# Fetching a block's keys and values with one 2 MB transfer instead of two of 1 MB, in a perceiver's second attention pass

## The chip, the cores and the metric

The kernel runs on one core of one Trainium2 chip. The metric is the device time of one execution, in microseconds (us). The program is written by hand, engine by engine: each engine has its own list of instructions and its own waits on semaphores, and no scheduler changes the order.

## The reference

The reference is a two-layer perceiver: 128 latent tokens of 512 features pass through a cross attention over 12,544 context rows, an attention with a state-space layer, a ternary feed-forward layer, then in the second layer another cross attention over the same context, a latent attention and a mixture of experts. The change touches only the second cross attention. Cut to what matters (`_qdq` rounds to 8 bits and back):

```python
def _L1_xattn_ref(x, cond, wq, bq, wkv, bkv, wp, bp):      # x: 128 tokens, cond: 12544 rows
    q = _qdq(x) @ _qdq(wq).T + bq
    kv = cond @ wkv.T + bkv
    k, v = jnp.split(kv, 2, axis=-1)
    ...                                                    # 16 heads of 32
    attn = jax.nn.softmax(jnp.einsum('bnhd,bmhd->bhnm', q, k) * scale, axis=-1)
    o = jnp.einsum('bhnm,bmhd->bnhd', attn, v).reshape(B, N, C)
    return _qdq(o) @ _qdq(wp).T + bp
```

## The kernel before, in words

The 12,544 context rows are cut into 25 blocks of 512 rows (`BLOCKS`, the last has 256), and a block into 4 tiles of 128 rows (98 tiles, `NT`). The second cross attention goes over them twice.

The first pass computes keys and values and, with them, only the maximum of the scores of each head. Values of the first 19 blocks (`FILLED_BLOCKS`) are computed earlier, tile by tile, in the gaps of the layers ahead. All keys and values go out to DRAM (`k_spill`, `v_spill`; `spill_keys` and `spill_values`, L387 to L395).

The second pass reads them back, block by block, into two buffers each (even and odd blocks), and does the softmax and the weighted sum with the maxima known. For a tile T TensorE does `turned_scores(T)` (L904: 4 matmuls of L912 with the maxima and 16 of L917 with the keys) into PSUM; ScalarE takes the exponentials (`weights`, L1351 to L1355); VectorE adds them up (L1747); and TensorE does `weigh(T)` (L921: 16 matmuls of L929 with the values). The profile counts an fp32 matmul of L917 or L929 twice, so a tile is 4 + 32 + 32 matmul records and as many weight loads. TensorE's order is `turned_scores(0)`, and then for each T `turned_scores(T + 1)`, `weigh(T)`.

All transfers of this pass are issued by SyncE's queue (SP), in one written order, `fetch(b)` for each block. Two semaphores tell SP when a buffer is free: `st_done` counts tiles whose scores are done, `pv_done` tiles whose values are summed. Keys of block b (L405) are fetched when the last tile of block b - 2 has its scores; then SP waits for that tile's `weigh` and fetches the values (L410). Behind some fetches SP issues weights for the next layer: four loads ahead of block 2 (`qa5`, `kva`, `qbn`, `qbp`), three behind block 3 (`rows5`, `ropes`, `kbk`), `kbv` behind block 5, and a quarter of `wo` (L445, 1 MB) behind blocks 7, 9, 11 and 13. TensorE waits for the keys ahead of the first scores of a block (L907) and for the values ahead of its first `weigh` (L924).

Of the kernel before, what the change touches and what calls it, by code (L numbers as in the profile page):

```python
# [23 lines left out]
F32 = mybir.dt.float32  # L24
# [7 lines left out]
P = 128  # L32
D = 512
# [14 lines left out]
KB = 512  # L48
BLOCKS = (LK + KB - 1) // KB
# [3 lines left out]
KEYS = [min(KB, LK - b * KB) for b in range(BLOCKS)]  # L53
TILES = [n // P for n in KEYS]
# [8 lines left out]
             kb=26496, s=32256, pT=21888, ocT=23936, ohT=28288)  # L63
# [3 lines left out]
FFN_W = dict(w1=10240, w2=15872, w3=0)  # L67
FFN_T = dict(e=22016, h=23424)
L1X_W = dict(raw_k=35584, wq=8192, wpT=42752, wp=44800, rows=46848, raw=(10240, 12288))
L1X_T = dict(wqT=8192, k=(0, 2048), v=(4096, 6144), kb=(8192, 10240), vb=(12288, 14336), p=(16384, 18432),  # L70
             oT=22528, sum=20480, qT=23808, mx=23040)
L1X_K = dict(h=(14336, 16384), l=(18432, 20480), qh=8192, ql=8704)
L1X_R = dict(kh=25344, kl=27392, vh=38528, vl=40576, ch=(29440, 31488), cl=(33536, 35584), mrow=24320, ones=24832,
# [5 lines left out]
             p=29440, v=27392, pT=25344, o=29440, rows=47872, ropes=48384, ident=48640)  # L79
# [54 lines left out]
def build(nc, A, out):  # L134
    with ExitStack() as st:
# [3 lines left out]
        def sem(name):  # L139
            return st.enter_context(nc.semaphore(name))  # L140
# [49 lines left out]
        def R(off, *shape, rows=P):  # L190
            n = 1
            for s in shape:
                n *= s
            v = big[0:rows, off:off + n]
            if len(shape) == 1:
                return v
            names = "abcd"[:len(shape)]
            return v.rearrange(f"p ({' '.join(names)}) -> p {' '.join(names)}",
                               **dict(zip(names, shape)))
# [5 lines left out]
        ctx_raw = [R(o, 4, KC, P) for o in L1X_W["raw"]]  # L205
        k_new = [R(o, 4, KB) for o in L1X_T["k"]]
        v_new = [R(o, 4, D) for o in L1X_T["v"]]
        k_old = [R(o, 4, KB) for o in L1X_T["kb"]]
        v_old = [R(o, 4, D) for o in L1X_T["vb"]]
        p_T = [R(o, 4, 512) for o in L1X_T["p"]]  # L210
        p_sum = R(L1X_T["sum"], 4, 512)
        qT = R(L1X_T["qT"], 4, P)
        peak = R(L1X_T["mx"], BLOCKS, H)
        k_spill = nc.dram_tensor("k_spill", (BLOCKS, P, 4, KB), F32).ap()
        v_spill = nc.dram_tensor("v_spill", (BLOCKS, P, 4, D), F32).ap()
        pe_s = Steps(sem("pe_steps"), PE_STEPS)
        act_s = Steps(sem("act_steps"), ACT_STEPS)
        dve_s = Steps(sem("dve_steps"), DVE_STEPS)
# [31 lines left out]
        key_upper = sem("key_upper_written")  # L250
        key_split = sem("key_split")
        max_done = sem("block_max_done")
        k_back = [sem("keys_loaded_even"), sem("keys_loaded_odd")]
        v_back = [sem("values_loaded_even"), sem("values_loaded_odd")]
        st_done = sem("turned_scores_done")
        exp_done = sem("weights_done")
        pv_done = sem("values_summed")
# [25 lines left out]
        def values_spilled_by(b):  # L283
            return sum(c % 2 == b % 2 for c in range(FILLED_BLOCKS, b + 1))
# [5 lines left out]
        first_t = [4 * b for b in range(BLOCKS)]  # L290
# [22 lines left out]
        def _(sp):  # L313
# [81 lines left out]
                sp.dma_start(v_spill[b, :, 0:nt, :], v_new[b % 2][:, 0:nt, :]).then_inc(v_spilled[b % 2], 16)  # L395

            def fetch(b):
                n, nt = KEYS[b], TILES[b]
                if b < 2:
                    sp.wait_ge(s_done, 4 * BLOCKS)  # L400
                    sp.wait_ge(ctx_split, BLOCKS)
                else:
                    sp.wait_ge(st_done, first_t[b - 1])
                sp.wait_ge(k_spilled[b % 2], 16 * (b // 2 + 1))
                sp.dma_start(k_old[b % 2][:, :, 0:n], k_spill[b, :, :, 0:n]).then_inc(k_back[b % 2], 16)  # L405
                if b >= 2:
                    sp.wait_ge(pv_done, first_t[b - 1])
                if b >= FILLED_BLOCKS:
                    sp.wait_ge(v_spilled[b % 2], 16 * values_spilled_by(b))
                sp.dma_start(v_old[b % 2][:, 0:nt, :], v_spill[b, :, 0:nt, :]).then_inc(v_back[b % 2], 16)  # L410

            for b in range(BLOCKS):
                if b + 2 < BLOCKS:
# [3 lines left out]
                if FILLED_BLOCKS <= b < BLOCKS - 2:  # L417
                    spill_values(b)
            fetch(0)
            fetch(1)  # L420
            spill_values(BLOCKS - 2)
            spill_values(BLOCKS - 1)
# [6 lines left out]
            for b in range(2, BLOCKS):  # L429
                fetch(b)  # L430
                if b == 3:
                    sp.wait_ge(*dve_s["xm4"])
                    sp.dma_start(R(L1A_T["rows"], D), A["rows5"].broadcast_to([P, D])).then_inc(L["l1a_k"], 16)
                    load(R(L1A_T["ropes"], 256), "ropes", "l1a_k")
                    load(R(w["kbk"], 2048), "kbk", "l1a_k")
                if b == 5:
                    load(R(w["kbv"], 2048), "kbv", "l1a_k")
                if b in (7, 9, 11, 13):
                    if b == 7:
                        sp.wait_ge(s_done, 4 * BLOCKS)  # L440
                        for odd in range(2):
                            sp.wait_ge(k_spilled[odd], 16 * ((BLOCKS + 1 - odd) // 2))
                            sp.wait_ge(v_spilled[odd], 16 * values_spilled_by(BLOCKS - 1 - (BLOCKS - 1 - odd) % 2))
                    o = 2048 * ((b - 7) // 2)
                    sp.dma_start(R(w["wo"] + o, 2048), A["wo5"][:, o:o + 2048]).then_inc(L["l1a_o"], 16)  # L445
# [132 lines left out]
        def _(pe):  # L578
# [137 lines left out]
            for b in range(NB):  # L716
                o = pk[:, b // 4, (b % 4) * WK:(b % 4 + 1) * WK]
# [12 lines left out]
            pT, kb = R(t["pT"], NB, P, rows=WK), R(t["kb"], NB, P, rows=WK)  # L730
# [56 lines left out]
            v = R(t["v"], D)  # L787
# [116 lines left out]
            def turned_scores(T):  # L904
                b, kt = T // 4, T % 4
                if kt == 0:
                    pe.wait_ge(k_back[b % 2], 16 * (b // 2 + 1))  # L907
                if T >= 1:
                    pe.wait_ge(exp_done, 2 * T - 1)
                for j in range(4):  # L910
                    r = slice(32 * j, 32 * j + 32)
                    mm(pk[:, (4 * T + j) % 7, :], ones_r[r, :], neg_max_rows[r, :], start=True, stop=False,  # L912
                       skip_group_check=True)
                for g in range(4):
                    for j in range(4):
                        r = slice(32 * j, 32 * j + 32)
                        m = mm(pk[:, (4 * T + j) % 7, g * P:(g + 1) * P], k_old[b % 2][r, g, kt * P:(kt + 1) * P],  # L917
                               qT[r, g, :], start=False, stop=(g == 3), skip_group_check=True)
                m.then_inc(st_done, 1)

            def weigh(T):  # L921
                b, kt = T // 4, T % 4
                if kt == 0:
                    pe.wait_ge(v_back[b % 2], 16 * (b // 2 + 1))  # L924
                pe.wait_ge(exp_done, 2 * T + 2)
                for g in range(4):
                    for j in range(4):
                        h = 4 * g + j
                        m = mm(pk[32 * j:32 * j + 32, 7, g * P:(g + 1) * P], v_old[b % 2][:, kt, 32 * h:32 * h + 32],  # L929
                           p_T[T % 2][:, j, g * P:(g + 1) * P], start=(T == 0 and g == 0), stop=(T == NT - 1),  # L930
                           skip_group_check=True)
                m.then_inc(pv_done, 1)
# [49 lines left out]
            pe.wait_ge(*act_s["wpT4"])  # L982
            pe.wait_ge(*dve_s["m4"])
            turned_scores(0)
            for T in range(NT):
                if T + 1 < NT:
                    turned_scores(T + 1)
                weigh(T)
# [78 lines left out]
            v, pT = R(t["v"], H, P), R(t["pT"], H, P)  # L1067
# [953 lines left out]
```

## Time and profile before

| | us |
|---|---|
| three timed runs | 1322.26, 1325.61, 1326.28 (median 1325.61) |
| the profiled execution | 1321.75 |
| its span, first to last instruction | 1319.8 |
| of that, the second pass (866.4 to 1125.8) | 259.4 |

The profile shows one execution. Its span plus 1.95 us around it is its time. Times within the span count from its first instruction. "Idle before" is time in which an engine did nothing ahead of an instruction, with what ended it; "issue" means that the profile shows nothing that the instruction waited for.

### The profile page before, as it was taken

Reading aid. Unit: us, or ns where it says so; the run is one execution under the profiler, and the core shown is the slowest. Engines: PE = TensorE matmul, PEld = TensorE weight load, DVE = VectorE, ACT = ScalarE, POOL = GpSimd, SP = SyncE. Lnnn points to the kernel's source line nnn. Section 1 sums busy time; section 2 is a strip of 40 time slices with the busy share of each in tenths; the row PEclk is TensorE's granted clock in tenths of the full one; section 3 lists DMA queues with packets and bytes.
Section 4 is the critical chain, followed back from the end, with each engine's and each line's share of the span. In section 5 each row is a group of like instructions: output and inputs, shape, how many; then the busy total and the mean of one; then the engine's idle time right before and its main releaser. Section 6 shows DMA issues by size and latency. Waiting matters only on the chain.

```text
span 1319.8 us, 27736 instructions
## 1 busy us (share of the span) xinstructions
PE 1216.2 (92%) x12351; PEld 915.1 (69%) x12351; DVE 788.1 (60%) x613; ACT 581.5 (44%) x828; POOL 409.4 (31%) x235
## 2 busy tenths in 40 slices
PE   6999999999899999999999999888989999697876
PEld 6877788777777666676767777667878788484411
DVE  1533869699952667665654334557989999433311
ACT  0231544766552444444444333156768778012100
POOL 5321214777723555666665324100000000000000
PEclk9999998999999999999999999999999999798998
DMA  9487534555534333333442331197767654375897
GB/s 351 180 317 312 212 136 133 164 177 183 180 129 151 128 128 128 128 128 128 152 150 82 142 130 67 46 391 284 259 244 268 214 197 160 116 283 193 337 409 300
DMA packets 61655, 257.92 MB, mean 195 GB/s; under 512 B 7312, under 2 KB 8976, under 8 KB 43616
## 3 DMA queue, kind: packets, MB, share of 16 engines
q1 hardware_dynamic: 54480, 242.18, 50.1%
q10 hardware_dynamic: 6048, 11.01, 2.4%
q0 software_dynamic: 1008, 2.95, 0.6%
q8 instruction: 98, 1.61, 0.5%
q14 instruction: 21, 0.17, 0.0%
HBM read 204.47 MB, written 51.64 MB: 194 GB/s over the span
## 4 chain that ended last, share of the span: by engine, by line
PE 65%; DVE 15%; issue 7%; DMA 5%; SPq 3%; ACT 3%; POOL 3%; DVEq 0%; POOLq 0%; ACTq 0%
PE pk L876 19%; PE pk L626 8%; PE pk L900 7%; PE pk L929 5%; PE pk L886 5%; PE pk L917 5%; DVE big L1747 4%; PE pk L603 4%; POOL fill_l L526 2%; PE pk L912 2%; DVE big L1724 2%; PE pk L595 2%; SPq L450 2%; DMA big<-k_spill 1%; DVE sc L1548 1%
## 5 line engine op out<-in xcount | busy, mean ns | idle before, releaser
L1724 DVE TENSOR_REDUCE big<-pk 128x4 f32<-128x2048 f32 (+1 forms) x100 | 224.9, 2249 | 192.2 <-PE pk L900 192.0
L1747 DVE TENSOR_TENSOR big<-big 128x2048 f32<-128x2048 f32 x97 | 222.3, 2292 | 32.2 <-ACT big L1353 13.2
L1172 ACT ACTIVATE big<-pk 128x512 f32<-128x512 f32 (+4 forms) x137 | 81.7, 608 | 309.4 <-PE pk L626 129.3
L526 POOL TENSOR_TENSOR fill_l<-big,fill_h 128x512 fp32r<-128x512 f32 x76 | 142.2, 1882 | 147.8 <-ACT fill_h L1172 147.8
L1334 ACT ACTIVATE big<-pk,cols 128x512 f32<-128x512 f32 (+1 forms) x100 | 68.0, 680 | 206.2 <-PE pk L876 127.7
L509 POOL TENSOR_TENSOR rstd<-var,mhalf 128x1 f32<-128x1 f32 x9 | 5.0, 551 | 433.2 <-DVE var L1765 307.2
L556 POOL TENSOR_TENSOR key_l<-big,key_h 128x512 fp32r<-128x512 f32 (+1 forms) x100 | 124.3, 1271 | 40.8 <-ACT key_h L1172 40.8
L626 PE MATMUL pk<-wv_h,fill_h 128*128 128x512 f32 x304 | 122.1, 402 | 10.3 <-POOL fill_l L526 10.3
L1353 ACT ACTIVATE big<-pk 128x1536 f32<-128x1536 f32 (+2 forms) x98 | 123.8, 1263 | 0.0
L626 PE MATMUL pk<-wv_h,fill_l 128*128 128x512 f32 x304 | 120.6, 397 | 0.0
L626 PE MATMUL pk<-wv_l,fill_h 128*128 128x512 f32 x304 | 120.4, 396 | 0.0
L929 PE MATMUL pk<-big 128*32 128x128 f32 x3136 | 110.7, 278 | 10.2 <-issue 8.8
L917 PEld LDWEIGHTS pk<-big 32*128 32x128 f32 x3136 | 106.8, 188 | 9.4 <-issue 5.9
L917 PE MATMUL pk<-big 32*128 32x128 f32 x3136 | 107.6, 273 | 3.7 <-issue 3.7
L929 PEld LDWEIGHTS pk<-big 128*32 128x32 f32 x3136 | 82.2, 110 | 25.0 <-issue 12.6
L564 POOL TENSOR_TENSOR ctx_l_a<-big,ctx_h_a 128x2048 fp32r<-128x2048 f32 (+1 forms) x13 | 57.5, 4425 | 95.6 <-ACT ctx_h_a L1324 95.6
L1351 ACT ACTIVATE big<-pk 128x512 f32<-128x512 f32 x98 | 58.7, 598 | 63.5 <-PE pk L917 49.1
L876 PE MATMUL pk<-ctx_h_a,wk_h 128*128 128x512 f32 (+1 forms) x208 | 84.0, 404 | 0.0
L876 PE MATMUL pk<-ctx_l_a,wk_h 128*128 128x512 f32 (+1 forms) x208 | 79.5, 382 | 0.0
L876 PE MATMUL pk<-ctx_h_a,wk_l 128*128 128x512 f32 (+1 forms) x208 | 79.5, 382 | 0.0
L876 PE MATMUL pk<-ctx_h_b,wk_h 128*128 128x512 f32 x192 | 79.4, 414 | 0.0
L564 POOL TENSOR_TENSOR ctx_l_b<-big,ctx_h_b 128x2048 fp32r<-128x2048 f32 x12 | 55.1, 4590 | 74.2 <-ACT ctx_h_b L1324 74.2
(325 smaller groups left out, 2178.2 us busy)
## 6 DMA issues: line engine op xcount, KB each, us to landing
big<-in_moe SPq DMA_DIRECT2D x96, 512.0 KB, 14.0
big<-in_ctxT SPq DMA_DIRECT2D x24, 1024.0 KB, 6.9
k_spill<-big SPq DMA_DIRECT2D x24, 1024.0 KB, 4.8
big<-k_spill SPq DMA_DIRECT2D x24, 1024.0 KB, 4.9
big<-v_spill SPq DMA_DIRECT2D x24, 1024.0 KB, 5.3
v_spill<-big SPq DMA_DIRECT2D x56, 256.0 KB, 3.8
big<-in_ctxT SPq DMA_DIRECT2D x54, 256.0 KB, 3.5
big<-in_w SPq DMA_DIRECT2D x6, 1024.0 KB, 10.6
```

What stands on the lines that cost most here:

```text
L526: nc.gpsimd.tensor_tensor(fill_l[i % 3][:, :, :], fill_raw[i % 3], fill_h[i % 3][:, :, :].bitcast(F32), ALU.subtract).then_inc(fill_split, 1)
L556: nc.gpsimd.tensor_tensor(key_l[b % 2][:, g, 0:n], k_new[b % 2][:, g, 0:n], key_h[b % 2][:, g, 0:n].bitcast(F32), ALU.subtract).then_inc(k ...
L564: nc.gpsimd.tensor_tensor(ctx_l[b % 2][:, 0:nt], ctx_raw[b % 2][:, 0:nt], ctx_h[b % 2][:, 0:nt].bitcast(F32), ALU.subtract).then_inc(ctx_s ...
L626: m = mm(pk[:, fill_bank(i), :], x[i % 3][:, k // 3, :], a[:, k // 3, :], start=(k == 0), stop=(k == 3 * KC - 1), skip_group_check=True)
L876: m = mm(pk[:, 4 + i % 4, 0:n], a[:, c, gs], x[b % 2][:, 0:nt, c, :], start=(c == 0 and j == 0), stop=(c == KC - 1 and j == 2))
L900: m = mm(pk[:, j, 0:n], q[r, g, :], x[b % 2][r, g, 0:n], start=(k == 0), stop=(k == 2), skip_group_check=True)
L917: m = mm(pk[:, (4 * T + j) % 7, g * P:(g + 1) * P], k_old[b % 2][r, g, kt * P:(kt + 1) * P], qT[r, g, :], start=False, stop=(g == 3), skip ...
L929: m = mm(pk[32 * j:32 * j + 32, 7, g * P:(g + 1) * P], v_old[b % 2][:, kt, 32 * h:32 * h + 32], p_T[T % 2][:, j, g * P:(g + 1) * P], start ...
L1172: return nc.scalar.activation(dst, src, ACT.Copy)
L1353: m = nc.scalar.activation(p_T[T % 2][:, 1:1 + n, :], pk[:, b1:b1 + n, :], ACT.Exp, scale=scale)
L1724: V.tensor_reduce(peak[:, b, 4 * g:4 * g + 4], pk[:, 0:4, 0:KEYS[b]], AX, ALU.max).then_inc(max_done, 1)
L1747: V.tensor_tensor(p_sum, p_sum, p_T[T % 2], ALU.add).then_inc(added, 1)
```

## The change

The two DRAM tensors become one, `kv_spill`, in which a block's partition holds 8 KB of keys and then 8 KB of values. The buffers on the chip are interleaved in the same way: even keys, even values, odd keys, odd values. `fetch(b)` issues one transfer of 2 MB with 16 KB per partition, on one semaphore, except for the last block, which keeps two. Since it fills both buffers, it waits for `pv_done` alone. The stores keep their number, order and size; in DRAM their partitions lie 16 KB apart instead of 8 KB.

```diff
-L1X_T = dict(wqT=8192, k=(0, 2048), v=(4096, 6144), kb=(8192, 10240), vb=(12288, 14336), p=(16384, 18432),
+L1X_T = dict(wqT=8192, k=(0, 2048), v=(4096, 6144), kb=(8192, 12288), vb=(10240, 14336), p=(16384, 18432),
...
-        k_spill = nc.dram_tensor("k_spill", (BLOCKS, P, 4, KB), F32).ap()
-        v_spill = nc.dram_tensor("v_spill", (BLOCKS, P, 4, D), F32).ap()
+        kv_spill = nc.dram_tensor("kv_spill", (BLOCKS, P, 2, 4, KB), F32).ap()
+        k_spill, v_spill = kv_spill[:, :, 0], kv_spill[:, :, 1]
+        kv_old = [R(o, 2, 4, KB) for o in L1X_T["kb"]]
...
             def fetch(b):
-                n, nt = KEYS[b], TILES[b]
                 if b < 2:
                     sp.wait_ge(s_done, 4 * BLOCKS)
                     sp.wait_ge(ctx_split, BLOCKS)
                 else:
-                    sp.wait_ge(st_done, first_t[b - 1])
+                    sp.wait_ge(pv_done, first_t[b - 1])
                 sp.wait_ge(k_spilled[b % 2], 16 * (b // 2 + 1))
-                sp.dma_start(k_old[b % 2][:, :, 0:n], k_spill[b, :, :, 0:n]).then_inc(k_back[b % 2], 16)
-                if b >= 2:
-                    sp.wait_ge(pv_done, first_t[b - 1])
                 if b >= FILLED_BLOCKS:
                     sp.wait_ge(v_spilled[b % 2], 16 * values_spilled_by(b))
-                sp.dma_start(v_old[b % 2][:, 0:nt, :], v_spill[b, :, 0:nt, :]).then_inc(v_back[b % 2], 16)
+                if b < BLOCKS - 1:
+                    sp.dma_start(kv_old[b % 2], kv_spill[b]).then_inc(kv_back[b % 2], 16)
+                else:
+                    n, nt = KEYS[b], TILES[b]
+                    sp.dma_start(k_old[b % 2][:, :, 0:n], k_spill[b, :, :, 0:n]).then_inc(kv_back[b % 2], 16)
+                    sp.dma_start(v_old[b % 2][:, 0:nt, :], v_spill[b, :, 0:nt, :]).then_inc(kv_back[b % 2], 16)
...
             def turned_scores(T):
                 b, kt = T // 4, T % 4
                 if kt == 0:
-                    pe.wait_ge(k_back[b % 2], 16 * (b // 2 + 1))
+                    pe.wait_ge(kv_back[b % 2], 16 * (b // 2 + 1 + (b == BLOCKS - 1)))
...
             def weigh(T):
                 b, kt = T // 4, T % 4
-                if kt == 0:
-                    pe.wait_ge(v_back[b % 2], 16 * (b // 2 + 1))
                 pe.wait_ge(exp_done, 2 * T + 2)
```

How the transfers stand in SP's list, first before, from the fetch of block 2 on (`turned_scores_done` is `st_done`, `values_summed` is `pv_done`):

```order
L405 DMA big<-k_spill 128x2048 [waits keys_spilled_even,turned_scores_done]
L410 DMA big<-v_spill 128x2048 [waits values_summed]
L405 DMA big<-k_spill 128x2048 [waits keys_spilled_odd,turned_scores_done]
L410 DMA big<-v_spill 128x2048 [waits values_summed]
L433 DMA big<-in_rows 128x512 [waits dve_steps]
L315 DMA big<-in_ropes 128x256
L315 DMA big<-in_kbk 128x2048
```

And the same place in SP's list now:

```order
L407 DMA big<-kv_spill 128x4096 [waits keys_spilled_even,values_summed]
L407 DMA big<-kv_spill 128x4096 [waits keys_spilled_odd,values_summed]
L434 DMA big<-in_rows 128x512 [waits dve_steps]
L315 DMA big<-in_ropes 128x256
L315 DMA big<-in_kbk 128x2048
```

The transfer of the keys has moved behind the wait for the values' buffer, and the two have become one.

On TensorE, before, the end of block 0 and the begin of block 1 (the first row is the first scores of block 1, the fourth is `weigh` of the last tile of block 0, the last is the first `weigh` of block 1):

```order
L912 MATMUL pk<-neg_max_rows,ones_r 128x512 [waits weights_done,keys_loaded_odd]
L912 MATMUL pk<-neg_max_rows,ones_r 128x512 x3
L917 MATMUL pk<-big 128x128 x16
L929 MATMUL pk<-big 32x128 [waits weights_done]
L929 MATMUL pk<-big 32x128 x15
L912 MATMUL pk<-neg_max_rows,ones_r 128x512 [waits weights_done]
L912 MATMUL pk<-neg_max_rows,ones_r 128x512 x3
L917 MATMUL pk<-big 128x128 x16
L929 MATMUL pk<-big 32x128 [waits weights_done,values_loaded_odd]
```

And there now:

```order
L913 MATMUL pk<-neg_max_rows,ones_r 128x512 [waits weights_done,keys_values_loaded_odd]
L913 MATMUL pk<-neg_max_rows,ones_r 128x512 x3
L918 MATMUL pk<-big 128x128 x16
L928 MATMUL pk<-big 32x128 [waits weights_done]
L928 MATMUL pk<-big 32x128 x15
L913 MATMUL pk<-neg_max_rows,ones_r 128x512 [waits weights_done]
L913 MATMUL pk<-neg_max_rows,ones_r 128x512 x3
L918 MATMUL pk<-big 128x128 x16
L928 MATMUL pk<-big 32x128 [waits weights_done]
```

The wait for the values has moved up from the first `weigh` of a block to its first scores; the matmuls stand as they did.

## Rows read from the trace of the kernel before

**Rows 1.** Windows: us, busy us (instructions) by engine, granted clock, DMA share, GB/s

```profile
core 0: us, PE busy (x) PEld busy (x) DVE busy (x) ACT busy (x) POOL busy (x), PEclk, DMA share, GB/s
866.40:1125.80 259.40, 240.04 (x6668) 200.29 (x6668) 223.56 (x98) 193.75 (x226) 0.00 (x0) 0.99 0.67 244
```

**Rows 2.** Timeline of PE: start, length, instruction; the scores of three tiles

```profile
998.53 0.51 PE L912 MATMUL pk<-neg_max_rows,ones_r 32*128 32x512 f32 x4
1000.87 0.50 PE L912 MATMUL pk<-neg_max_rows,ones_r 32*128 32x512 f32 x4
...
1007.88 0.51 PE L912 MATMUL pk<-neg_max_rows,ones_r 32*128 32x512 f32 x4
```

**Rows 3.** Timeline of DVE: seven additions without a pause

```profile
990.34 16.67 DVE L1747 TENSOR_TENSOR big<-big 128x2048 f32<-128x2048 f32 x7 [1.50 <-ACT big L1355]
```

**Rows 4.** Timeline of SP's queue: values of blocks 4 and 24, issues around block 13

```profile
909.31 0.33 SPq L410 DMA_DIRECT2D big<-v_spill  x1
...
997.66 0.32 SPq L405 DMA_DIRECT2D big<-k_spill  x1
1001.00 0.32 SPq L410 DMA_DIRECT2D big<-v_spill  x1
1001.36 0.43 SPq L445 DMA_DIRECT2D big<-in_wo  x1
...
1109.91 0.33 SPq L410 DMA_DIRECT2D big<-v_spill  x1
```

**Rows 5.** Issue to landing of all of L405, all of L410, of L445 at 1001.36

```profile
DMA to landing us min/median/max: 3.7/4.9/18.4
...
DMA to landing us min/median/max: 3.7/5.3/16.3
...
DMA to landing us min/median/max: 7.3/7.3/7.3
```

**Rows 6.** The page: engines and instructions; DMA queue 8

```profile
PE 1216.2 (92%) x12351; PEld 915.1 (69%) x12351; DVE 788.1 (60%) x613; ACT 581.5 (44%) x828; POOL 409.4 (31%) x235
...
q8 instruction: 98, 1.61, 0.5%
```

**Rows 7.** Waits from 916 to 1118 us: who for whom, us, times, longest

```profile
PE pk L929 <- issue: 4.5, 5, 1.8
PE pk L917 <- issue: 3.7, 5, 1.0
```

**Rows 8.** Timeline of PE: two stops in the second pass

```profile
982.10 1.07 PE L929 MATMUL pk<-big 128*32 128x128 f32 x30 [1.78 <-issue]
...
987.75 0.50 PE L917 MATMUL pk<-big 32*128 32x128 f32 x6 [0.93 <-issue]
```

**Rows 9.** DMA in 979.60:979.66, 985.25:985.30, 1007.93:1007.97, 881.40:881.43: packets, MB, share

```profile
q8 instruction: 1, 0.02, 93.3%
...
q8 instruction: 1, 0.02, 114.5%
...
q8 instruction: 1, 0.02, 150.0%
...
q8 instruction: 1, 0.02, 230.8%
```

**Rows 10.** Blocks 0 and 2: timeline of SP and PE

```profile
866.44 0.50 PE L912 MATMUL pk<-neg_max_rows,ones_r 32*128 32x512 f32 x4 [1.59 <-ACT big L1172]
...
879.45 0.33 SPq L410 DMA_DIRECT2D big<-v_spill  x1
...
893.29 0.50 PE L912 MATMUL pk<-neg_max_rows,ones_r 32*128 32x512 f32 x4 [2.68 <-DMA big<-k_spill]
```

**Rows 11.** Timeline: a stop behind block 3; windows: just behind it, and 916 to 1117

```profile
904.24 1.07 PE L929 MATMUL pk<-big 128*32 128x128 f32 x30 [2.17 <-issue]
...
905.33:908.70 3.37, 3.37 (x56) 3.00 (x60) 0.95 (x1) 0.91 (x2) 0.00 (x0) 0.50 0.57 238
...
916.20:1117.00 200.80, 192.32 (x5444) 161.06 (x5441) 182.90 (x81) 156.54 (x185) 0.00 (x0) 1.00 0.65 233
```

More of the change, by code:

```diff
@@ L252, in build @@
         max_done = sem("block_max_done")
-        k_back = [sem("keys_loaded_even"), sem("keys_loaded_odd")]
-        v_back = [sem("values_loaded_even"), sem("values_loaded_odd")]
+        kv_back = [sem("keys_values_loaded_even"), sem("keys_values_loaded_odd")]
         st_done = sem("turned_scores_done")
```

## The prediction

> **What bounds the kernel now.** I began with busy time by stretch. The change acts in the second pass, 866.4 to 1125.8, where TensorE is busy 240.0 of 259.4 us and VectorE 223.6 [rows 1]. TensorE's timeline gives its pace where nothing stops it: a tile every 2.34 us, a block of four in 9.35 [rows 2]. VectorE adds seven tiles in 16.67 us, 2.38 a tile, 9.5 a block [rows 3]. Both are near 9.4. SP's queue gives the pace that is reached: values of block 4 are issued at 909.31 and of block 24 at 1109.91, 20 blocks in 200.6 us, 10.03 each [rows 4]. In the same view 8 of the 20 periods lie between 9.34 and 9.44, and the long ones reach 12.94. So about half a microsecond a block is lost now. The waits say how: in this stretch TensorE stood 4.5 and 3.7 us for nothing that the profile names [rows 7].
>
> Those stops are TensorE waiting for its own instructions. Its 24,702 records come with 98 packets of 16 KB on queue 8, one per 252 records [rows 6]. A tile is 136 records, so TensorE needs a packet each 4.4 us. The two stops end at 982.10 and 987.75 [rows 8]. Inside the DMA a packet begins in the windows at 979.60 and at 985.25 [rows 9], each 2.5 us ahead of the end of a stop. When TensorE steps into a packet, it asks for the next. From the step at 982.10 to the packet at 985.27 it had to wait 3.2 us, and the stop that followed was 0.93. The step before lies 4.4 us of work ahead of the break at 980.3 (982.10 less its idle 1.78), so near 975.7; the packet at 979.6 waited some 4 us, and the stop was 1.78 [rows 8, 9]. A wait of up to 2.3 us thus costs nothing and the rest is idle time. The waits are served when data transfers ahead have drained: the keys' transfer up to 979.6, the values' with a quarter of `wo` behind them up to 985.2. In the third window the packet begins at 1007.95, behind values and `wo` that were issued at 1001.00 and 1001.36 [rows 4, 9].
>
> **The change part by part.** *Time of the fetch.* The keys were issued at 997.66, the values at 1001.00 [rows 4]. The pair now goes out at the later time: the keys lose 3.34 us. From that issue TensorE reaches the first scores of the block at 1007.88, 6.88 us later [rows 2, 4].
>
> *Length of the fetch.* No 2 MB transfer is in the trace. One of 1 MB lands in 4.9 us at the median, half of one (the last block) in 3.7 [rows 5]. With 1.2 us for each half MB that makes 7.3 for 2 MB, the low bound. The upper is both one after the other, 4.9 + 5.3 = 10.2. The nearest row is values and `wo` together: 2 MB issued within 0.36 us, landed 0.36 + 7.3 = 7.7 after the first issue [rows 4, 5]. I take 7.7. TensorE would then wait 7.7 - 6.88 = 0.8 us in each undisturbed block. The values are no longer needed early but can't gain from that: they are awaited earlier than before.
>
> *Behind the waiting instruction.* The wait is TensorE's, ahead of L913. Behind it in order stands `weigh` of the previous tile, whose end frees the next buffer. So the loop is closed: issue, 7.7 us, then scores and `weigh`, 2.47 us from the start of the scores at 998.53 to the next issue at 1001.00 [rows 2, 4]. A block can't take less than 10.17 us. ScalarE and VectorE starve with it; VectorE's 9.5 is then not the limit.
>
> *Instruction packets.* [...] Values and `wo` held the packet of the third window until 6.95 us after issue; I take 6.9 for the new transfer. TensorE's steps drift through the block (544 records are two packets and 40 records over), so each place x between 0 and 4.45 us after the issue is met about equally often. A step in the first 0.5 us gets in ahead of the data. Later ones would wait 6.9 - x. I cap this at 4.2 us: the longer wait above is some 4, and in the queue of weights at 881.4, where more than 4 MB stood ahead, a packet still got through in the midst of a transfer [rows 9]. So steps from 0.5 to 2.7 wait 4.2 and stop TensorE 1.9 us, which swallows the 0.8 of the data; from 2.7 to 3.8 the stop falls from 1.9 to 0.8; for the rest the data's 0.8 stands. The mean is (0.5 x 0.8 + 2.2 x 1.9 + 1.1 x 1.35 + 0.65 x 0.8) / 4.45 = 1.48 us. A block takes 9.35 + 1.48 = 10.83 instead of 10.03: **+0.80 us x 20 blocks = +16.0 us** for blocks 4 to 23. Bounds: with 7.3 to land and no packet later than today, 9.77 a block; the 12 periods shorter than that are short by 3.9 us together, so +3.9. Without the cap a step waits up to 6.4 and stops TensorE up to 4.1; the mean becomes (0.5 x 0.8 + 3.3 x 2.45 + 0.65 x 0.8) / 4.45 = 2.0, a block 11.4, +27 us.
>
> *Block 2.* Its keys were issued ahead of its values and held TensorE 2.68 us, to 893.29, since the next layer's weights stood ahead in the queue. The values landed at 879.45 + 16.3 = 895.7 [rows 5, 10]. Queued behind the same weights, the pair can land only then: **+2.4 us**. Block 3 starts from there and has 6.9 to 7.7 like the others, but its stop for a packet (2.17 us, ended at 904.24 [rows 11]) covers that today and I leave it there. Blocks 0 and 1 cost nothing: the first scores wait for ScalarE, not for data, until 866.44 [rows 10]. Without that cover it would be the 2.4 us by which a second MB lands behind a first.
>
> *The clock.* [...] Behind the stops of 1.78 and 0.93 the clock held, as in all of 916 to 1117 (1.00). Mine are of 1.9, so I count nothing; nine blocks with a stop as long as 2.17 would be 15 us, which goes to the upper bound.
>
> *The rest.* SP issues 24 transfers fewer, of 0.32 us, on a queue that waits in each block: nothing. The stores go to rows 16 KB apart; SP reuses a store's buffer two blocks later, and a 1 MB transfer lands in 5 us of a period several times that: nothing, unless stores slowed fourfold. The last block keeps two transfers of half a MB; both now at the later time, 5 us against 6.9: nothing.
>
> **Sum.** 1321.75 + 16.0 + 2.4 = 1340.2 for the profiled execution. That one is the fastest of the four shown, 3.9 below the median of the three runs, 1325.61, so I put 1341.
>
> [...]
>
> **The rivals.** *Only the data is late.* Instruction packets stop TensorE no more than today, or at the same moments as the data. Then each block shorter than 10.17 is lengthened to it: 15 of the 20, by 9.1 us together, + 2.4: 1333. For it: the wait for data gives packets time to arrive. Against: a step within 2.7 us of the issue stops TensorE before it gets to the data.
>
> *No cap.* A packet waits for all of the 2 MB: 1321.75 + 27 + 2.4 = 1351, and to 1366 with the half clock. For it: all waits beside a single transfer lasted to its end.
>
> *The pair lands in time, and one transfer in a block disturbs less than two.* If 2 MB land within 9.5 - 2.47 = 7.0 us and packets get in between the pieces of a transfer within 2.3 us, as at 881.4, the stops go and VectorE's 9.5 sets the pace: 20 x 0.5 = 10 us less, + 2.4: 1314, faster. It decides at 7.0 us of landing; the nearest row says 7.7, the low bound 7.3. [...] Without the second half, the block stays at 10.0 and only block 2's 2.4 is left: 1324, no change.
>
> That the transfer is not one of 2 MB can be left out: SP's list has it.
>
> **How the numbers follow.** Forecast 0.50, only data 0.20, no cap 0.16, no change 0.08, faster 0.06. A measurement tells this kernel from no change beyond about 0.3%, 4 us. The range runs from 1328 (block 2 and +3.9) to 1362 (no cap, with most of the half clock). Slower 0.86, within 0.3% 0.08, faster 0.06.
>
> **What would show it.** In the changed kernel's trace: landing of L407 near 7.7 us at the median; TensorE's L913 waiting for `kv_spill`, under 1 us at a time, in half of the blocks; stops of L918 and L928 with no cause named, near 1.9 us, adding up to some 20 us; blocks 4 to 24 of SP's issues 10.8 us apart; VectorE idle in each block. I am wrong if the landing is under 7.0, if the stops are as rare as now, or if they pass 3 us and the half clock follows them.

## The result and the profile after

The changed kernel takes 1352.71 us (median of four runs, 1346.35 to 1355.4); the kernel before took 1324.22 beside it on the same chip. The ratio is 1.0196, with an interval of 1.0166 to 1.0225: slower by 2%, some 26 to 28 us where 15 to 18 had been forecast (1341 against 1325.61, or +16.0 and +2.4). In a second session the changed kernel was run again: 1348.66 us, ratio 1.0196 once more. Two executions in a slower state of the chip, at a granted clock of 0.80 and 0.55, are left out of all figures below (1478.85 us of a variant and 1970.67 us of the kernel before).

The profiled execution of the changed kernel took 1350.9 us, with a span of 1349.0; of before 1321.75. Its second pass runs from 869.3 to 1155.8. In the windows view that stretch answers to [rows 1]:

```profile
core 0: us, PE busy (x) PEld busy (x) DVE busy (x) ACT busy (x) POOL busy (x), PEclk, DMA share, GB/s
869.30:1155.80 286.50, 247.67 (x6668) 205.84 (x6668) 223.60 (x98) 193.77 (x226) 0.00 (x0) 0.95 0.59 221
```

The counts of instructions are those of before, 6668 on TensorE and 98 on VectorE, and VectorE is busy for the same 223.6 us. The stretch is 27 us longer (286.5 against 259.4), and TensorE is idle for 39 us of it in place of 19. TensorE is also busy 7.6 us longer for the same work, at a mean clock of 0.95 in place of 0.99. The DMA engines are less busy than before (0.59 against 0.67, 221 GB/s against 244): what is missing is not bandwidth over the pass, but data at the moment when it is due.

The waits of blocks 4 to 24 (from the first scores of block 4, at 924.57, to those of block 24, at 1147.44) answer to [rows 7]. Each line gives who waited for what, the us in total, how often, and the longest:

```profile
PE pk L913 <- DMA big<-kv_spill: 19.6, 16, 2.5
PE pk L918 <- issue: 3.6, 3, 1.3
PE pk L928 <- issue: 2.9, 3, 1.2
```

The two lines "issue" (TensorE waiting for its own instructions: each of these stops ended 2.24 to 2.43 us after a packet of the instruction queue, queue 8, had begun) sum to 6.5 us in 6 stops, less than the 8.2 us in 10 stops of before. New is the first line: the first scores of a block (L913) wait 19.6 us for keys and values, in 16 of 20 blocks. Before, no block here waited for data.

SP's queue and three landings show how long a block takes now. The first fence is SP's timeline, the second, from the DMA view of single blocks, gives the time from issue to landing of the fetches that were issued at 1063.07, 1097.05 and 1107.27.

```profile
915.75 0.33 SPq L407 DMA_DIRECT2D big<-kv_spill  x1
...
1063.07 0.32 SPq L407 DMA_DIRECT2D big<-kv_spill  x1
1074.54 0.32 SPq L407 DMA_DIRECT2D big<-kv_spill  x1
...
1097.05 0.32 SPq L407 DMA_DIRECT2D big<-kv_spill  x1
1107.27 0.32 SPq L407 DMA_DIRECT2D big<-kv_spill  x1
...
1140.11 0.37 SPq L410 DMA_DIRECT2D big<-kv_spill  x1
```

```profile
big<-kv_spill SPq DMA_DIRECT2D x1, 2048.0 KB, 9.0
...
big<-kv_spill SPq DMA_DIRECT2D x1, 2048.0 KB, 7.7
...
big<-kv_spill SPq DMA_DIRECT2D x1, 2048.0 KB, 7.6
```

From the issue for block 4 to that for block 24 it is 1140.11 - 915.75 = 224.4 us for 20 blocks, 11.22 each (10.03 before [rows 4]). The fetch of 1097.05 landed after 7.7 us, and the next could be issued 10.22 after it. The one of 1063.07 landed after 9.0, and the next came 11.47 later. The difference is 2.5 both times: the scores and `weigh` that stand between the landing and the next issue (2.47 by [rows 2, 4]). So these blocks last as long as their fetch takes to land, plus 2.5.

TensorE's timeline at those landings, and at three more stops. Behind the form stands the idle time before the instruction and what ended it:

```profile
898.68 0.80 PE L913 MATMUL pk<-neg_max_rows,ones_r 32*128 32x512 f32 x4 [3.40 <-DMA big<-kv_spill]
910.42 1.07 PE L928 MATMUL pk<-big 128*32 128x128 f32 x29 [1.45 <-issue]
...
946.89 0.80 PE L913 MATMUL pk<-neg_max_rows,ones_r 32*128 32x512 f32 x4 [2.48 <-DMA big<-kv_spill]
...
1070.80 0.41 PE L928 MATMUL pk<-big 128*32 128x128 f32 x4 [0.79 <-issue]
1072.08 0.50 PE L913 MATMUL pk<-neg_max_rows,ones_r 32*128 32x512 f32 x4 [0.87 <-DMA big<-kv_spill]
...
1104.81 0.50 PE L913 MATMUL pk<-neg_max_rows,ones_r 32*128 32x512 f32 x4 [0.81 <-DMA big<-kv_spill]
```

The block that ends the list (fetch of 1097.05, landed in 7.7) waits 0.81 us. In the block of 1063.07 TensorE stopped 0.79 for instructions and then 0.87 for data as well: the landing, at 9.0, had moved back too.

Where the 29.2 us between the two spans went: 2.9 before the second pass (no part of the change; in the second profile of the same kernel the pass starts 1.7 earlier than before); 2.5 up to the first scores of block 2 (898.68 less 869.35, against 893.29 less 866.44); 3.0 in blocks 2 and 3; 22.0 in blocks 4 to 23, between first scores (23.8 between SP's issues); 1.2 less behind them. In the second profile of the changed kernel (span 1341.3) the same pieces are -1.7, 2.7, 2.7, 19.3 and -1.4. What all runs share is thus some 5 us for blocks 0 to 3 and 19 to 22 for blocks 4 to 23.

### The profile page after: what moved, and what is told of

It reads as the page before. It is cut to its first block, busy times and chain, and to the rows that moved or that the text cites. A ratio compares the mean times of both kernels' runs of the same rounds, so it can differ in the third digit from the quotient of the medians.

```text
span 1349.0 us, 27681 instructions
## 1 busy us (share of the span) xinstructions
PE 1225.4 (91%) x12351; PEld 922.6 (68%) x12351; DVE 788.8 (58%) x613; ACT 581.5 (43%) x828; POOL 411.3 (30%) x235
## 3 DMA queue, kind: packets, MB, share of 16 engines
q10 hardware_dynamic: 6048, 11.01, 2.4%
## 4 chain that ended last, share of the span: by engine, by line
PE 61%; DMA 14%; DVE 10%; issue 6%; SPq 3%; ACT 3%; POOL 3%; POOLq 0%; DVEq 0%
PE pk L877 19%; DMA big<-kv_spill 12%; PE pk L627 8%; PE pk L901 6%; PE pk L887 5%; PE pk L604 4%; PE pk L928 3%; PE pk L918 3%; PE pk L596 3%; POOL fill_l L527 2%; DVE big L1723 2%; SPq L451 2%; PE pk L913 2%; ACT big L1291 1%; PE pk L583 1%
## 5 line engine op out<-in xcount | busy, mean ns | idle before, releaser
L918 PEld LDWEIGHTS pk<-big 32*128 32x128 f32 x3136 | 110.9, 196 | 10.4 <-issue 6.3
L918 PE MATMUL pk<-big 32*128 32x128 f32 x3136 | 111.6, 280 | 6.6 <-issue 6.5
## 6 DMA issues: line engine op xcount, KB each, us to landing
big<-in_w SPq DMA_DIRECT2D x6, 1024.0 KB, 10.2
```

## The experiments

The change does three things at once: keys are requested later, as late as values; the first scores wait for all of a block; and two transfers become one, between interleaved buffers. The first three runs take these apart. The period given for each run is the time per block between the first scores of block 4 and those of block 24 in its one profile: 10.04 us before, 11.14 and 11.01 in the two profiles of the changed kernel.

**Both late.** The kernel before, with keys requested when values are:

```diff
-                    sp.wait_ge(st_done, first_t[b - 1])
+                    sp.wait_ge(pv_done, first_t[b - 1])
```

> The kernel before, with its two transfers of 1 MB, but the keys are also fetched only when the values' buffer is free; TensorE still waits for each of the two by itself. Theory (the loss is that TensorE waits for all 2 MB, 7.6 us undisturbed and 8.4 to 9.4 us with an instruction packet served in their midst, with only 6.9 us to spare): the keys alone land in about 5 us, so no wait for data in blocks 4 to 24, and only some more stops for instruction packets: 1326 to 1335. Rival (the traffic in one bunch holds up the instruction packets, and these stops are most of the loss): the bunch is the same, so 1342 to 1353.

Measured: 1335.05 us, ratio 1.0075 (1.0047 to 1.0104), a period of 10.61 us: at the upper end of the first theory, well under the rival. Waits in blocks 4 to 24:

```profile
PE pk L929 <- issue: 9.3, 10, 2.1
PE pk L917 <- issue: 5.9, 7, 1.6
```

No block here waits for data: the keys, issued first, land in 5.0 us at the median. The stops for instructions have nearly doubled, from 8.2 to 15.2 us, and 6.8 us of the stretch ran at half clock (none before [rows 11]). So the requests of 2 MB at one moment cost some 10 us, even where nothing of them is late. Of the 11.3 us by which the 20 blocks grew in this profile, the stops are 7.0, and the half clock accounts for up to 3.4 more.

**The layout alone.** The changed kernel's interleaved buffers and DRAM rows, with the two transfers and the waits of before (the edit is against the kernel before):

```diff
-L1X_T = dict(wqT=8192, k=(0, 2048), v=(4096, 6144), kb=(8192, 10240), vb=(12288, 14336), p=(16384, 18432),
+L1X_T = dict(wqT=8192, k=(0, 2048), v=(4096, 6144), kb=(8192, 12288), vb=(10240, 14336), p=(16384, 18432),
...
-        k_spill = nc.dram_tensor("k_spill", (BLOCKS, P, 4, KB), F32).ap()
-        v_spill = nc.dram_tensor("v_spill", (BLOCKS, P, 4, D), F32).ap()
+        kv_spill = nc.dram_tensor("kv_spill", (BLOCKS, P, 2, 4, KB), F32).ap()
+        k_spill, v_spill = kv_spill[:, :, 0], kv_spill[:, :, 1]
```

> The change's layout alone: one DRAM tensor with 16 KB a partition and block, interleaved buffers, but two transfers of 1 MB at the old times and on their own semaphores. Theory: stores and layout cost nothing, 1320 to 1328, the second pass 259 us long. Rival (stores to rows 16 KB apart slow the stages ahead, where the changed kernel was 2.9 us behind before its second pass began): 1326 to 1330, all of it ahead of the second pass.

Measured: 1323.68 us, ratio 0.9994 (0.9972 to 1.0015), a period of 10.05 us. The layout and the stores to rows 16 KB apart cost nothing that the runs can tell.

**Both late, and one wait.** As the first run, and TensorE waits for both transfers ahead of a block's first scores:

```diff
+                    pe.wait_ge(v_back[b % 2], 16 * (b // 2 + 1))
...
-                if kt == 0:
-                    pe.wait_ge(v_back[b % 2], 16 * (b // 2 + 1))
```

> As the first, and TensorE waits for keys and values together ahead of a block's first scores: the changed kernel but for the layout and the size of the transfers (two of 1 MB, 8 KB a partition). Theory (lateness, not the merge): as the changed kernel, 1346 to 1355, the wait for data near 23 us in all. Rival (one transfer in 16 KB pieces holds up instruction packets longer, and is held up longer itself): 1334 to 1343.

Measured: 1344.94 us (median of three, just under the theory's 1346), ratio 1.0162 (1.0102 to 1.0222), a period of 10.96. That interval is wide and overlaps with the changed kernel's, so the two were measured once more on one chip.

> The kernel before with both 1 MB transfers released by the end of the block's use and one wait for both, once more beside the changed kernel: 1343 to 1350 us; by the theory that the merge as such costs nothing, the changed kernel's time within 0.4%.

> The changed kernel itself, on the same chip as the next run. If the merge as such costs nothing beside lateness and the joint wait, both lie within 0.4% of each other, at 1344 to 1353 us. If pieces of 16 KB cost on their own, this one is 4 to 8 us slower than the next.

Measured: 1350.7 us for the two transfers with one wait (1347.91 to 1353.66; ratio 1.0196, 1.0166 to 1.0227), and 1348.66 for the changed kernel (1343.43 to 1354.79; ratio 1.0196, 1.0164 to 1.0228). They are 0.15% apart. Waits of the two-transfer kernel in blocks 4 to 24 (period 11.17):

```profile
PE pk L913 <- issue: 20.7, 14, 2.9
PE pk L928 <- issue: 3.4, 3, 1.8
PE pk L918 <- issue: 2.9, 2, 1.7
PE pk L913 <- ACT big L1352: 1.7, 1, 1.7
```

and of the changed kernel in its second profile:

```profile
PE pk L913 <- DMA big<-kv_spill: 21.0, 18, 2.0
PE pk L918 <- issue: 4.4, 4, 1.7
PE pk L928 <- issue: 2.7, 3, 1.2
```

The lines nearly agree. (L913 behind two semaphores is put down to "issue", and once to ScalarE; in the kernel with the same late requests and without the joint wait, that line is absent.) The landings agree too: of the two transfers the second lands 8.1 us after its own issue at the median, 8.5 after the first one's, and the one transfer of 2 MB takes 8.6 to 8.7. So merging costs nothing by itself that these runs can tell (about 0.3%, 4 us). Late requests cost some 10 us, and the wait for the whole block 12 to 16 us more.

**Four buffers.** The changed kernel with a ring of four buffers, so that a fetch of 2 MB goes out up to three blocks ahead; the next layer's `wo` comes at the pass's end, since its place holds two of the buffers.

```diff
-L1X_T = dict(wqT=8192, k=(0, 2048), v=(4096, 6144), kb=(8192, 12288), vb=(10240, 14336), p=(16384, 18432),
+L1X_T = dict(wqT=8192, k=(0, 2048), v=(4096, 6144), kb=(8192, 12288, 0, 4096), vb=(10240, 14336, 2048, 6144), p=(16384, 18432),
...
-                    sp.wait_ge(pv_done, first_t[b - 1])
+                    sp.wait_ge(pv_done, first_t[b - 3])
```

> The changed kernel with four buffers of keys and values instead of two (the two new ones lie where the first pass kept its fresh keys and values), so that a block is fetched up to three blocks ahead with the same transfers of 2 MB; the output weights that went there go in at the end of the pass. Theory: no wait for data at all, also not in blocks 2 and 3; stops for instruction packets stay, 0.5 to 1 us a block: 1315 to 1328. Rival (bunching is most of it): 1335 to 1345.

Measured: 1331.7 us, ratio 1.0045 (1.002 to 1.0071), a period of 10.37. The faster time that I expected did not come; it lies between the theory and its rival. Waits in blocks 4 to 24:

```profile
PE pk L919 <- issue: 6.0, 7, 1.8
PE pk L929 <- issue: 5.5, 6, 1.3
PE pk L914 <- issue: 1.5, 1, 1.5
```

No wait for data is left, yet TensorE still stops 13.0 us for its instructions, more than the 8.2 of before, although `wo` no longer passes in these blocks. Lateness was therefore not the whole of it. With 2 MB in one go the stops for instructions grow although nobody waits for the data.

**Smaller bursts, four buffers.** From block 4 on the fetch is cut into two transfers of 1 MB, two tiles apart, and in a second kernel into four of 512 KB, one a tile:

```diff
+                of = 2 if 4 <= b < BLOCKS - 1 else PARTS[b]
+                for i in range(of):
+                    if i:
+                        sp.wait_ge(pv_done, first_t[b - 3] + i * 4 // of)
+                    part(b, i, of)
```

> Four buffers as in the run before, but from block 4 on a block's keys and its values come as two transfers of 1 MB, two key tiles apart; data is never late. Theory A (an instruction packet of TensorE waits behind the burst that is in front of it, so the stops follow the size of one burst): stops fall back to those of the kernel before, some 8.5 us in twenty blocks, the period from 10.37 to about 10.0 us a block, the whole at 1320 to 1330 us. Theory B (what counts is how many bytes pass in a block, not in how large a piece): the period stays at 10.3 to 10.4 us and the whole at 1329 to 1335 us.

> As the run with halves, but four transfers of 512 KB a block, one for each key tile (blocks 0 to 3 still come as 2 MB). Theory A: a packet now waits about 2 us at most, which TensorE's queue covers, so hardly a stop is left: a period of about 9.6 us a block, the whole at 1310 to 1322 us. Theory B: the period stays at 10.3 to 10.4 us, 1329 to 1335 us. Theory C (small bursts meet a packet more often, and the short stops add up to the same): 10.0 us a block, as with halves, 1320 to 1330 us.

Measured: 1325.29 us with halves (ratio 1.0009, 0.9979 to 1.004; period 10.17) and 1324.73 with quarters (0.9996, 0.9974 to 1.0017; period 10.06). Waits with quarters, blocks 4 to 24:

```profile
PE pk L935 <- issue: 3.5, 5, 1.0
PE pk L945 <- issue: 2.0, 6, 0.6
PE pk L930 <- issue: 0.6, 2, 0.3
```

The stops fall with the size of a burst: 13.0 us with 2 MB, 8.3 with 1 MB, 6.1 with half a MB, one profile of each, and none of the last is longer than 1.0. So the burst counts (theory A over B; the intervals of 2 MB and 1 MB overlap a little, so this rests on the stops and the periods). But theory A missed at 512 KB: a period of 9.6 was expected and 10.06 came, no better than the kernel before. That is the time of theory C, and its reason holds in part: the stops are more and shorter, 13 in place of 10, but they do not add up to the same. The stops left explain 0.3 us a block above 9.35; where the rest lies I did not find.

**Three buffers, quarters, weights spread.** All blocks in quarters, and the next layer's weights in pieces of 512 KB, one a block, beside a quarter:

```diff
+                    part(b, i, of)
+                    if i == 1:
+                        next_weights()
```

> Three buffers, all blocks in quarters of 512 KB, one for each key tile, and the next layer's weights cut to 512 KB pieces too, one a block instead of in bursts early in the pass; the first half of the last weight comes at the pass's end. Theory A: no stop is left in blocks 2 to 24, a period of about 9.6 us, and the early stops (9 us) go as well: 1302 to 1314 us, faster than the kernel before by over 0.9%. Theory B: 1322 to 1335 us. Theory C: 1316 to 1326 us. Against all of them: the last weight is now late at the pass's end, which would add up to 8 us there.

Measured: 1332.52 us, ratio 1.0038 (1.0012 to 1.0064): a miss for A and C, and at the upper end of B. From the first scores of block 0 to those of block 4 it took 41.8 us in place of 49.7, so the early stops did go. Later a block took 10.75. Waits from 912 to 1130:

```profile
PE pk L951 <- issue: 8.0, 7, 3.3
PE pk L961 <- issue: 7.5, 6, 2.5
PE pk L946 <- issue: 1.4, 1, 1.4
```

The longest of them, and SP's queue ahead of it:

```profile
1038.71 0.32 SPq L408 DMA_DIRECT2D big<-kv_spill  x1
1039.07 0.43 SPq L440 DMA_DIRECT2D big<-in_kbv  x1
1041.17 2.65 SPq L408 DMA_DIRECT2D big<-kv_spill  x2
```

```profile
1047.40 1.46 PE L951 MATMUL pk<-big 32*128 32x128 f32 x24 [3.31 <-issue]
```

A quarter, a piece of weights 0.36 us behind it, and two more quarters within 2.65 us from 1041.17: 2 MB requested in 5.1 us, in pieces. The instruction packet began at 1044.97, 2.4 us ahead of the end of the stop. Weights and quarters together seem to have rebuilt the burst, and the stops rose from 6.1 to 16.9 us; since this kernel also has one buffer less, no run shows the spreading alone to be the cause. What was won early, 8 us, was lost again later, 14 us.

**Pieces of 4 KB.** The changed kernel with a gap in DRAM behind each 4 KB, so that one transfer of 2 MB moves in pieces of 4 KB; and the same for the two transfers of the kernel before:

```diff
-        kv_spill = nc.dram_tensor("kv_spill", (BLOCKS, P, 2, 4, KB), F32).ap()
+        kv_spill = nc.dram_tensor("kv_spill", (BLOCKS, P, 4, 2 * KB + 16), F32).ap()
```

> The changed kernel with the same single transfer of 2 MB and the same waits, but its 16 KB a partition lie in DRAM as four pieces of 4 KB (a gap of 64 bytes behind each), so that the DMA engines move 4 KB at a time. Theory D (an instruction packet of TensorE waits behind a fixed number of pieces already in the engine's queue, about seven of 16 KB): it now waits about 1 us in place of 4, the stops that no data names fall from 6.5 us to under 3 in blocks 4 to 24, the packet still takes its 0.9 us out of the transfer: 1340 to 1347 us, a period of 10.7 to 11.0. Theory E (it waits behind bytes, whatever the pieces): stops as before, landings 0.2 us longer for the overhead of more pieces: 1350 to 1358 us, a period of 11.1 to 11.4.

> The kernel before with its two transfers and waits, its 8 KB a partition cut into two pieces of 4 KB. Theory D: the stops of 8.5 us in blocks 4 to 24 fall to about half, 1316 to 1323 us in all, a little faster than before. Theory E: no change, 1322 to 1330 us.

Measured: 1365.47 us (ratio 1.0301, 1.0267 to 1.0334; period 11.93) for the merged one, 1328.06 (1.0014, 0.9992 to 1.0037; period 10.18) for the two transfers. Theory D fell: smaller pieces help neither. The DMA view of the merged kernel (last column: median from issue to landing), and then its waits in blocks 4 to 24:

```profile
big<-kv_spill SPq DMA_DIRECT2D x24, 2048.0 KB, 9.2
```

```profile
PE pk L918 <- DMA big<-kv_spill: 32.5, 19, 2.8
PE pk L933 <- issue: 2.1, 3, 0.8
PE pk L923 <- issue: 0.3, 1, 0.3
```

The stops for instructions did fall, to 2.4 us, as D had said, but with two transfers they did not (10.2 us against the 8.2 of before), so the size of the pieces alone does not set them. In the merged kernel the landing grew by 0.5 us against the 8.7 of the 16 KB pieces, and the waits for data by some 12 us; of the stretch, 30.7 us ran at half clock. E missed here as well, since it expected 0.2 us for the landing; with two transfers its forecast of no change came. The merged run fits the loop from the other side: of the 16 to 18 us by which its 20 blocks are longer than the changed kernel's, 0.5 us more in each landing makes some 10, and the half clock came on top.

## Why the prediction was right in direction and short in size

**The bound.** TensorE with a data wait in a closed loop, "issue, 7.7 us, then 2.47", was right. Of the five fetches that landed in 7.6 to 7.7, four were followed by the next issue after 10.13 to 10.22, against 10.17 forecast (the fifth after 10.83: TensorE ran at half clock until 953.25 and came to that block late, with no wait at all). For the four TensorE waited 0.72 to 0.81, against 0.8 [rows 2, 4].

**What the stops are.** That TensorE stops for its own instructions can be read from the order of the trace. Each of the ten stops that [rows 7] count in the kernel before ended 2.20 to 2.49 us after a packet of queue 8 had begun. From the end of the stop at 904.24 to that at 1063.38 the windows view has 8417 records of TensorE, and the DMA view 33 packets, 255 records to a packet:

```profile
904.24:1063.38 159.14, 150.83 (x4208) 126.13 (x4209) 140.87 (x62) 119.41 (x139) 0.00 (x0) 0.99 0.68 244
...
q8 instruction: 33, 0.54, 1.3%
```

From the end of the stop at 888.46 of the changed kernel to that at 1093.09 it is 9455 records and 37 packets. "Steps into a packet, asks for the next" rests on this: cut into 33 stretches of 255 records, the one from 904.24 to 1063.38 has one packet in each, begun 0.08 to 4.16 us behind the first record of its stretch. So does "up to 2.3 us costs nothing": of the 42 stretches that begin between 916 and 1112.4, 32 had their packet by 2.43 us, and no stop of 0.17 us or more followed; the other ten had it after 2.70 to 4.16, and a stop followed each, 2.2 to 2.6 us shorter than that wait. For "gets in ahead of the data" the changed kernel's two profiles show the place: four stretches that began 0.21 to 0.43 us after a fetch's issue had their packet 0.58 to 0.86 us later (of two at 0.55 one after 0.28 us and one after 2.87), and those that began 0.76 to 2.6 us after it waited 2.96 to 4.08 us, where the prediction had 4.2.

**The landing: the step that failed.** The 7.7 us for 2 MB hold for 7 of the 20 fetches of blocks 4 to 23 (7.62 to 7.93). The other 13 took 8.42 to 9.38. The trace puts an instruction packet into each of those 13, twelve begun 4.3 to 6.5 us after the fetch's issue and one 6.8; beside the other 7, packets began within 1.2 us of the issue, or from 6.65 on, when the data was almost through. (So the one at 6.8, with a landing of 9.38, is not explained by its packet.) The second profile repeats it: 15 of the 20 fetches with a packet begun 3.4 to 6.5 us after the issue landed in 8.37 to 9.01, the other 5 in 7.69 to 8.06. For the fetch of 1063.07 the DMA view shows it, first from the issue to 1068.36, then from there to 1068.40 (queue 1 carries the data, queue 8 the instructions; behind them stand pieces, MB, and the pieces' time as a share of the window, over 100% where they outlast it):

```profile
q1 hardware_dynamic: 93, 1.52, 82.0%
...
q8 instruction: 1, 0.02, 152.0%
q1 hardware_dynamic: 1, 0.02, 95.5%
```

93 of the 128 pieces of 16 KB of this transfer had begun when the packet of TensorE began. It took 1.0 us. The 13 fetches of this kind landed 1.1 us later than the other 7 (8.83 against 7.73 at the mean). The mean landing is 8.45; with 2.47 that makes 10.92 of the 11.22 measured. The other 0.3 lies between landing and next issue: 6 us in the 20 blocks, 3.8 of them in three blocks (fetches of 937.47, 973.69 and 1127.60) where TensorE ran at half clock just behind the landing. No run removed the packets, so that they cause the later landing is inferred from these fetches and not shown by an experiment.

The view of line L407 gives the median directly, where [rows 5] stood before:

```profile
L407 SPq DMA_DIRECT2D big<-kv_spill x24: 319/320/367, 859.9 to 1127.6; - x24
...
DMA to landing us min/median/max: 7.6/8.7/15.2
```

**"Swallows the 0.8 of the data".** This failed with it. I let a stop for instructions take the place of the wait for data. By the reading above, the packet that ends the stop pushes the data back, so that both are paid (0.79 and 0.87 in the rows at 1070.80 and 1072.08). The weighed mean of 1.48 us a block had the wrong parts: stops of 1.9 us, some 20 us in all, were expected, and 6.5 came, the longest 1.3; waits for data of under 1 us in half of the blocks were expected, and 19.6 us in 16 blocks came, up to 2.5. That the stops are as rare as before (6 in place of 10) is one of the signs by which the prediction said that it would be wrong, and as to the stops it was. Between SP's issues 11.22 a block came for 10.83, so +23.8 us for +16.0 (+22.0 between first scores, and +19.3 in the second profile). One reading was off as well: 980.3 less 4.4 is 975.9, not 975.7, so the packet of 979.6 had waited 3.7 us and not some 4; a lower cap in place of the 4.2 would have made the sum, already short, shorter still.

**The clock counted as nothing.** This was too little. Between blocks 4 and 24, 13.7 us ran at half clock, a loss of at most 6.8 us, if all of it was TensorE's time. One of these stretches follows the wait of 2.48 at 946.89:

```profile
946.42:953.20 6.78, 6.31 (x100) 5.42 (x104) 3.20 (x2) 2.00 (x3) 0.00 (x0) 0.50 0.19 41
```

The granted clock is 0.50. The others follow waits of 1.88 and 2.00 for data, while the waits of 2.13 at 971.23 and of 2.02 at 1060.61 were followed by none. In the second profile only 3.4 us ran so, which goes with its smaller +19.3. This is a term that the runs vary in. The 15 us that the upper bound had for it, nine stops of 2.17 us with 1.7 us lost behind each, no run shows: [rows 11] have one such stop, with 3.37 us at 0.50 behind it.

**The cap.** That an instruction packet gets in amid a transfer of 2 MB was right (the rows above). The rival without a cap, 1351 to 1366, was wrong in its mechanism, though the time of 1352.71 lies in it: no stop in these blocks passed 1.3 us (1.7 in the second profile), where that rival had up to 4.1. By the same token it is luck that the time lies inside the stated range: what reached above 1341 there was kept for longer stops with the half clock behind them, and what filled it was the later landing. The packets of [rows 9] at 979.6 and 985.2 came as the data ahead drained: from half a us at 978.6 and at 984.25 to the half us from 979.65 and from 985.3, what the engines moved fell from 492 to 213 GB/s and from 442 to 66. The packet at 1068.36 came earlier: the first piece of the transfer had begun at 1064.03, 4.3 us before, and 35 of the 128 pieces were still to begin. If each of the 16 engines has eight of them, 4.9 us at 0.61, none was through; that is an estimate.

**Block 2** was right: +2.4 forecast, +2.5 and +2.7 measured, with a wait of 3.40 at 898.68 where 2.68 stood [rows 10]. That block 3 adds nothing was wrong: blocks 2 and 3 together gave another 3.0 us, 2.7 in the second profile, with a stretch of half clock behind each of the stops at 898.68 and 910.42.

**The rest** at nothing was right: the stores by the run with the layout alone, SP's 24 issues fewer by the pair with one wait, and behind block 24 the time did not grow (1.2 us less).

**The rivals.** "Only the data is late", 1333, came nearest to the mechanism: the stops for instructions did not grow (6.5 us, against 8.2), and the landing sets most blocks. Its time was low because it used 7.7 for the landing. "Lands in time" needed a landing of 7.0 and fell with the 7.6 at best.

## What to carry to other kernels

A transfer that a double buffer can only request late has a fixed time until it must land; work out the loop (issue, landing, work up to the next issue) before merging two transfers, and use the landing with everything that shares the DMA engines in it, TensorE's instruction packets too. Joining two transfers makes the earlier need wait for the later buffer and the later landing: here that was the whole cost (2%) as far as the runs can tell, and the joining itself was worth nothing either way. Where DMA is busy anyway, keep bursts apart (here 1 MB in place of 2 took the stops from 13.0 to 8.3 us, and smaller ones gained no more time), and count every other load that falls into the same moment.

## What the runs showed of the hardware that was not expected

- Where no data is awaited, instruction stops of TensorE grow with the bytes that are requested at one moment: over 20 blocks with four buffers 13.0 us with 2 MB, 8.3 with 1 MB, 6.1 with 512 KB (one profile of each). Where the 2 MB are awaited as well, in the changed kernel, they came to 6.5.
- A fetch of 2 MB lands 1.1 us later where an instruction packet of 0.9 us begins in its midst (13 of 20 fetches, 8.83 against 7.73 us; 12 of the 13 with the packet at 4.3 to 6.5 us).
- Beside the 40 fetches of blocks 4 to 23 in the two profiles no instruction packet began between 1.3 and 3.4 us after the issue: they come at once or late in the transfer.
- A piece of 4 KB occupies a DMA engine for 159 ns (merged kernel with 4 KB pieces) and one of 16 KB for 611 (changed kernel), medians of blocks 4 to 24; the 2 MB in pieces of 4 KB landed in 9.2 us in place of 8.7 (medians too).
